# Two more chunks of a sparse layer sent through sorted pairs, with element-wise work moved between engines and the instruction order searched again

## The edit

1. Chunks 2 and 3 of the first run become a sorted stage; the dense jobs fall from six to four.
2. `ln_scale` moves from DVE to ACT, with GpSimd making its bias; `f_wu` and `rec_half` move from DVE to ACT; `s_w` moves from DVE to GpSimd, and its halving of a bias is done once, in `w_split`.
3. The tables of lengths, the offsets and the sets of dense jobs that use tanh (`ATTENDS`), two pairs of banks (`DOUBLED`) or an early drain (`DRAINS`) are new; `place()` may now pick among pieces that are ready within `NEAR` of the first; `w_split` waits in the plan for blocks of F1.

```diff
-SPARSE = [('S2', (0, 1))]
+SPARSE = [("S1", (2, 3)), ("S2", (0, 1))]
-ATTENDS = (1, 2, 3, 4)
+ATTENDS = (1, 2)
 EARLY = (0,)
-DOUBLED = (5,)
-DRAINS = (3, 5)
+DOUBLED = (3,)
+DRAINS = (1, 3)
...
-            [(("w_split", q), [("wg",)]) for q in range(4)]]
+            [(("w_split", q), [("wg",), ("f_up", 3 * q + 2)]) for q in range(4)]]
...
-REST = -80
+REST = -150
 FAVOUR = dict(
...
+NEAR = dict(PE=0.14, ACT=0.29, POOL=0.17, DVE=0.22, SP=0.06)
...
-            soon = min(at for at, _ in heads)
+            soon = min(at for at, _ in heads) + NEAR[e]
...
+            def ln_scale(stage, c):                      # ACT
+                act.wait_ge(ln_rs, nth("ln_rstd", stage, c))
+                for t in range(c * TI, (c + 1) * TI):
+                    last = nc.scalar.activation(n_tm[:, t, :], x[:, t, :], ACT.Identity, bias=minus[:, t:t + 1], scale=rstd[:, t:t + 1])
+                last.then_inc(ln_nrm, 1)
+            def f_wu(n):                                 # ACT
...
+                nc.scalar.activation(wcur[:, n % 2, 1, :], w_all[:, bass.ds(v + F0, F0)], ACT.Copy).then_inc(f_wup, 1)
+            def rec_half(c, k):                          # ACT
...
+                nc.scalar.activation(tanh, tanh, ACT.Copy, bias=0.5, scale=0.5).then_inc(rec_half_done, 1)
...
-                nc.gpsimd.tensor_tensor(r, r, const[:, C_POW:C_POW + TI], ALU.pow).then_inc(ln_rs, 1)
+                link(nc.gpsimd.tensor_tensor(r, r, const[:, C_POW:C_POW + TI], ALU.pow))
+                m = minus[:, c * TI:(c + 1) * TI]
+                link(nc.gpsimd.tensor_tensor(m, mv[:, c * TI:(c + 1) * TI, 0], r, ALU.mult))
+                nc.gpsimd.tensor_tensor(m, none[:, :], m, ALU.subtract).then_inc(ln_rs, 1)
...
+            def s_w(m):                                  # GpSimd
...
+                for b, v in enumerate(values):
+                    last = nc.gpsimd.tensor_tensor(scur[:, m % 2, b, :], w_hi_all[:, bass.ds(v, SW)], w_lo_all[:, bass.ds(v, SW)], ALU.add)
+                last.then_inc(s_wd, 1)
...
-            def ln_scale(stage, c):                      # DVE
...
-                    last = ts(n_tm[:, t, :], x[:, t, :], mv[:, t, 0:1], rstd[:, t:t + 1], ALU.subtract, ALU.mult)
...
-            def f_wu(n):                                 # DVE
...
-                nc.vector.tensor_copy(wcur[:, n % 2, 1, :], w_all[:, bass.ds(begins[m][i] + F0, F0)]).then_inc(f_wup, 1)
...
-            def s_w(m):                                  # DVE
...
-                    last = tt(scur[:, m % 2, b, :], w_hi_all[:, bass.ds(v, SW)], w_lo_all[:, bass.ds(v, SW)], ALU.add)
-                link(last)
-                ts(scur[:, m % 2, 0:many, 2 * P + 2], scur[:, m % 2, 0:many, 2 * P], 0.5, None, ALU.mult).then_inc(s_wd, 1)
```

More of the change, by code:

```diff
@@ L107 @@
               rec_project=.9, rec_down=1.75, g_logits=1.4, route_turn=.5, g_gate=.76, g_up=.76, g_down=.88,
[L108 to L112, removed]
-               att_pv_out=.38, att_turn_out=.27, s_exp=.3, s_wout=.6, s_xcopy=.6, s_tanh=1.7, s_yout=.6)
@@ L114 @@
[L114 to L118, removed]
+              g_turn=.5, att_qk=1.1, att_v=.7, att_max=.6, att_shift=0.33, att_exp=.6,
@@ new lines @@
+              att_pv=.8, att_gather=.5, att_turn=0.25, att_out=.3,
+              s_logits=1.2, s_count=.8, s_wturn=.5, s_b2=1.2, s_xturn=.5, s_gate=.89, s_up=.89, s_down=.89)
+ACT_LEN = dict(ln_scale=1.25, ln_hi=.6, ln_copy=.6, f_gap=.25, f_xcopy=.6, f_silu=.6, f_wg=.65, rec_half=.55, f_wu=.65, rec_gates=.65, rec_keep=.55, g_exp=.3, route_out=0.95,
+               g_silu=.69, g_tanh=1.36, g_sum=.6, att_qk_hi=.6, att_exp_out=.85,
+               att_pv_out=.38, att_turn_out=.27, s_exp=.3, s_wout=.6, s_xcopy=.6, s_tanh=1.7, s_yout=.6)
@@ new lines @@
+POOL_LEN = dict(ln_rstd=1.9, pool_setup=2.5, vpad_clear=1.2, f_scatter=2.53, f_gather=2.53, g_weigh=1.4, bo_add=1.4, s_scatter=2.53, s_gather=2.53, s_w=3.2)
+DVE_LEN = dict(setup=2.1, ln_stats=1.25, ln_lo=.69, f_lg=.2, f_top=.66, f_index=1.65,
+               f_hot=.6, f_gates=.2, f_base=1.1, f_pos=1.3, f_blocks=.9, f_mul=.69, f_yout=.69, f_comb=0.85,
+               rec_value=.8, rec_input=.75, rec_scan=1.35, rec_add=.7, w_split=2.2, wa_split=2.2, aug_split=5.2,
+               g_sigmoid=0.95, g_groups=1.45, g_choose=1.35, g_top=1.45, g_places=.5, g_weights=1.7,
@@ L119 @@
                g_scale=.75, g_mul=.75, g_add=.69, att_qk_split=.75, att_v_out=.56,
                att_max_out=1.1, att_shift_out=.43, att_norm=.6, att_add=.25,
-               s_sigmoid=.6, s_groups=1.7, s_choose=1.6, s_top=2.5, s_hot=1.3, s_base=1.3, s_pos=2.2, s_blocks=2.1,
-               s_weights=1.8, s_badd=.69, s_w=1.7, s_scale=.95, s_mul=.95, s_comb=.78)
+               s_sigmoid=1.5, s_groups=1.7, s_choose=1.6, s_top=2.5, s_hot=1.3, s_base=1.3, s_pos=2.2, s_blocks=2.1,
+               s_weights=1.8, s_badd=.69, s_scale=1.0, s_mul=1.0, s_comb=1.05)
@@ L126 @@
 HOP = .25
-LANDING = dict(s_zero=15., s_scatter=1.3, s_load=2.9, s_store=2.4, s_gather=1.5, f_scatter=1.3, f_load=2.9, f_store=2.4, f_gather=1.5, g_wbc=3.1, g_wTm=2.5, route_out=2.5, wa_in=5., aug_in=4.)
+LANDING = dict(s_zero=15., s_scatter=2.53, s_load=2.9, s_store=2.4, s_gather=2.53, f_scatter=2.53, f_load=2.9, f_store=2.4, f_gather=2.53, g_wbc=3.1, g_wTm=2.5, route_out=0.95, wa_in=5., aug_in=4.)
 BEGINS = dict(x0=6.5, x1=7.5, x2=9., x3=10., consts=4., smalls=16., wf=32., wg=50., zeros0=10., zeros1=36.)
@@ new lines @@
+    dense={0: -40, 1: -15, 2: -81, 3: -10},
+    weigh={0: 18, 1: 53, 2: -80},
+    hidden={0: 20, 1: 36, 2: 28, 3: 41},
+    blocks={0: 119, 1: 64},
+    gates={0: -1, 1: 22},
+    send={0: -80, 1: 20},
+    fetch={1: -154},
+    f_send={0: 163, 1: 80, 2: 10, 3: -20},
+    f_fetch={0: -150, 1: -66, 2: -11, 3: -20},
+    f_blocks={0: 25, 1: -150, 2: 3, 3: 54},
+    f_gates={0: 152, 1: -10, 2: -31, 3: 9},
+    f_route={0: 79, 1: -150, 2: 150},
+    recur={0: 80, 1: -5, 2: 21, 3: 17},
+    route={0: 19, 1: -20, 2: 6, 3: -10},
@@ new lines @@
+    ends={0: 39, 2: -11},
+    scores={0: 43, 1: 40, 2: -20, 3: -21},
+    heads={0: 95, 1: 36, 2: -150, 3: 36},
+    keys={0: 80, 1: 37, 2: -18, 3: -26},
+    softmax={0: 150, 2: 1, 3: -150},
+    places={0: -41, 1: 10},
+    shares={0: -10, 1: -67},
+    norm={('F1', 0): -61, ('F1', 2): -8, ('F1', 3): -164, ('F2', 0): -44, ('F2', 1): 5, ('F2', 2): -31, ('A', 0): -15, ('A', 1): 86, ('A', 2): -6, ('A', 3): -40, ('G1', 0): -15, ('G1', 1): -10, ('G2', 2): -31, ('G2', 3): 20, ('S1', 2): -20, ('S1', 3): -20, ('S2', 0): -34, ('S2', 1): 150, ('B', 2): 3, ('B', 3): 6},
@@ L483 @@
+    splits={0: -69, 1: -150, 2: 10, 3: 150},
 )
+NEAR = dict(PE=0.14, ACT=0.29, POOL=0.17, DVE=0.22, SP=0.06)
 def part_of(piece):
@@ L713, in build @@
         rstd = sb("rstd", [P, CH * TI])
+        minus = sb("minus", [P, CH * TI])
+        none = sb("none", [P, TI])
         mpad = sb("mpad", [P, SEQ // P, P])
@@ L1277, in f_wg @@
                 i = n - f_blocks_of(m)[0]
-                if i == 0:
+                if m not in begins:
                     begins[m] = block_begins(act, mybir.EngineType.Activation, m)
@@ L1282, in f_wg @@
                 nc.scalar.activation(wcur[:, n % 2, 0, :], w_all[:, bass.ds(begins[m][i], F0)], ACT.Copy).then_inc(f_wgate, 1)
+            def f_wu(n):
+                m = f_group_of(n)
+                if m not in begins:
+                    begins[m] = block_begins(act, mybir.EngineType.Activation, m)
+                if n >= 2:
+                    act.wait_ge(f_umm, n - 1)
+                v = begins[m][n - f_blocks_of(m)[0]]
+                nc.scalar.activation(wcur[:, n % 2, 1, :], w_all[:, bass.ds(v + F0, F0)], ACT.Copy).then_inc(f_wup, 1)
             def f_silu(n):
@@ L1302, in rec_keep @@
                 nc.scalar.activation(out, tanh, ACT.Copy, bias=0.5, scale=-0.5).then_inc(rec_kept, 1)
+            def rec_half(c, k):
+                act.wait_ge(rec_sig, nth("rec_gates", c, k + 1))
+                tanh = (r_g, r_both[EH - P:P, :])[k]
+                nc.scalar.activation(tanh, tanh, ACT.Copy, bias=0.5, scale=0.5).then_inc(rec_half_done, 1)
             def g_exp(j):
@@ L1411, in s_yout @@
                 nc.scalar.activation(yb[:, m % YB, 0:w, :], pc[:, 0:w * D].rearrange("p (b d) -> p b d", b=w), ACT.Copy).then_inc(s_you, 1)
-            mine = dict(s_exp=s_exp, s_wout=s_wout, s_xcopy=s_xcopy, s_tanh=s_tanh, s_yout=s_yout, ln_copy=ln_copy, ln_hi=ln_hi_part, f_gap=f_gap, f_xcopy=f_xcopy, f_silu=f_silu, f_wg=f_wg, rec_gates=rec_gates,
-                        rec_keep=rec_keep,
+            mine = dict(s_exp=s_exp, s_wout=s_wout, s_xcopy=s_xcopy, s_tanh=s_tanh, s_yout=s_yout, ln_scale=ln_scale, ln_copy=ln_copy, ln_hi=ln_hi_part, f_gap=f_gap, f_xcopy=f_xcopy, f_silu=f_silu, f_wg=f_wg, f_wu=f_wu, rec_gates=rec_gates,
+                        rec_keep=rec_keep, rec_half=rec_half,
                         g_exp=g_exp, route_out=route_out, g_silu=g_silu, g_tanh=g_tanh, g_sum=g_sum,
@@ L1441, in ln_rstd @@
```

(50 more changed lines are left out.)

## The computation

```python
x = x + 0.5 * _L0_ffn_ref(_ln(x), ...)     # F1: 8 experts, top 2, hidden 512
x = x + _L0_attn_ref(_ln(x), ...)          # A:  gated recurrence over the tokens, 192 channels
x = x + 0.5 * _L0_ffn_ref(_ln(x), ...)     # F2: as F1
x = x + 0.5 * _L1_ffn_ref(_ln(x), ...)     # first run of the second layer's experts
x = x + _L1_attn_ref(_ln(x), ...)          # 16 heads of 8, causal, within a sequence
x = x + 0.5 * _L1_ffn_ref(_ln(x), ...)     # second run of the same experts

def _L1_ffn_ref(x, Wg, W1, b1, W2, b2, W3, b3):      # 16 experts, 4 groups, hidden 128
    s = sigmoid(x @ Wg.T)
    # the 2 best groups of 4, then the 4 best experts in them; weights w = 2.5 * s / sum(s)
    for e in range(16):
        we = sum(weights * (indices == e))           # 0 for 12 of the 16
        h = silu(x @ W1[e].T + b1[e]) * (x @ W3[e].T + b3[e])
        y = y + (h @ W2[e].T + b2[e]) * we[:, None]
    return y
```

## Where the time went without the edit

| | before |
|---|---|
| median of 3 runs | 903.43 us (902.79 to 906.99) |
| the profiled execution's own time | 904.54 us |
| its span in the profile | 902.7 us |
| TensorE matmul (PE) busy | 823.8 us, 91% |
| weight load (PEld) busy | 650.7 us, 72% |
| VectorE (DVE) busy | 621.1 us, 69% |
| ScalarE (ACT) busy | 385.1 us, 43% |
| GpSimd (POOL) busy | 352.8 us, 39% |
| mean granted TensorE clock | 0.991 |

### One profiled run, no edit

The page is one execution under the profiler, slowest core; times in us unless marked ns, Lnnn a source line. Parts: engine busy times, 40 slices in busy tenths (PEclk is TensorE's granted clock), DMA queues, the critical chain, the costliest instruction groups (busy, mean ns, idle before and its releaser), DMA issues.

```text
span 902.7 us, 16953 instructions
## 1 busy us (share of the span) xinstructions
PE 823.8 (91%) x5798; PEld 650.7 (72%) x5798; DVE 621.1 (69%) x1697; ACT 385.1 (43%) x673; POOL 352.8 (39%) x350
## 2 busy tenths in 40 slices
PE   3279998999999899999899999999999999999797
PEld 2179997898889898787556657666566688765464
DVE  6454447772877267635999786776996699888852
ACT  1024434432534245432345545455443476754322
POOL 2670034037402570333762232213268500077663
PEclk9999999999999999999999999999999999999999
DMA  9934121014202321322321212111111232143151
GB/s 311 366 103 123 49 68 46 19 34 120 60 13 63 103 80 27 121 70 73 90 71 36 84 38 60 53 44 36 36 59 42 77 90 84 56 138 100 55 172 56
DMA packets 77290, 75.05 MB, mean 83 GB/s; under 512 B 6836, under 2 KB 60372, under 8 KB 77208
## 3 DMA queue, kind: packets, MB, share of 16 engines
q1 hardware_dynamic: 64808, 58.02, 20.9%
q0 software_dynamic: 6144, 12.60, 4.8%
q10 hardware_dynamic: 6256, 3.36, 1.3%
HBM read 52.72 MB, written 21.23 MB: 82 GB/s over the span
## 4 chain that ended last, share of the span: by engine, by line
PE 61%; DVE 17%; POOL 8%; issue 7%; DMA 4%; ACT 2%; DVEq 0%; SPq 0%; POOLq 0%; ACTq 0%
PE pu L980 6%; PE py L1008 6%; PE py L1070 6%; PE pg L980 5%; POOL yk L1473 4%; POOL sorted_x L1462 4%; PE pexp L1140 2%; PE pmax L1115 2%; PE pg L909 2%; PE pmax L1117 2%; PE pexp L1142 2%; PE pu L909 2%; PE pc L1155 2%; PE pg L911 2%; PE pg L910 2%
## 5 line engine op out<-in xcount | busy, mean ns | idle before, releaser
L1486 POOL TENSOR_TENSOR hid<-hid,wbc 128x512 f32<-128x512 f32 x96 | 123.6, 1291 | 209.1 <-DVE hid L1800 185.4
L1688 DVE TENSOR_TENSOR f_hid<-pu,f_gt 128x512 f32<-128x512 f32 x92 | 63.3, 688 | 88.2 <-PE pu L980 74.4
L1288 ACT ACTIVATE f_gt<-pg 128x512 f32<-128x512 f32 x92 | 54.9, 597 | 145.6 <-PE pg L980 145.5
L980 PE MATMUL pu<-xT,w_room 128*128 128x128 f32 x736 | 100.1, 280 | 3.5 <-DVE f_hid L1688 3.0
L980 PE MATMUL pg<-xT,w_room 128*128 128x128 f32 x736 | 100.3, 280 | 0.7 <-ACT xT L1271 0.7
L1008 PE MATMUL py<-wf,f_hid 128*128 x736 | 97.8, 276 | 2.3 <-DVE yb L1695 2.2
L980 PEld LDWEIGHTS pu<-xT,w_room 128*128 128x128 f32 x736 | 91.6, 195 | 8.0 <-issue 7.3
L980 PEld LDWEIGHTS pg<-xT,w_room 128*128 128x128 f32 x736 | 92.2, 196 | 4.5 <-issue 2.6
L1473 POOL DMA_INDIRECT yk<-sorted_y,slots x64 | 63.2, 987 | 80.3 <-DMA sorted_y<-yb 62.5
L1008 PEld LDWEIGHTS py<-wf,f_hid 128*128 128x128 f32 x736 | 90.1, 192 | 3.9 <-issue 3.2
L1462 POOL DMA_INDIRECT sorted_x<-n_tm,slots x64 | 65.0, 1016 | 56.5 <-DVE slots L1656 38.0
(11 more groups left out here) (319 smaller groups left out, 1739.1 us busy)
## 6 DMA issues: line engine op xcount, KB each, us to landing
wbc<-w_scr SPq DMA_DIRECT2D x96, 256.0 KB, 3.2
xb<-sorted_x SPq DMA_DIRECT2D x31, 256.0 KB, 3.0
wf<-in_wf SPq DMA_DIRECT2D x8, 768.0 KB, 13.6
sorted_y<-yb SPq DMA_DIRECT2D x20, 256.0 KB, 2.4
sorted_x<-mpad ACTq DMA_DIRECT2D x2, 1472.0 KB, 24.7
sorted_s<-yb SPq DMA_DIRECT2D x11, 256.0 KB, 2.3
w_in<-in_wg SPq DMA_DIRECT2D x4, 512.0 KB, 11.1
sorted_x<-mpad SPq DMA_DIRECT2D x1, 1536.0 KB, 8.5
```

The source lines that it names most:

```text
L980: last = nc.tensor.matmul(bank[:, f * P:(f + 1) * P], wcur[:, n % 2, k, f * P:(f + 1) * P], of_block(n), start=True, stop=True)
L1288: nc.scalar.activation(f_gt[:, n % 2, :], pg[0][:, :], ACT.Silu).then_inc(f_silud, 1)
L1486: nc.gpsimd.tensor_tensor(hid[:, n % 4, :], hid[:, n % 4, :], wbc[:, n % 4, :], ALU.mult).then_inc(weighted, 1)
L1688: tt(f_hid[:, n % (FLAG + 1), :], pu[0][:, :], f_gt[:, n % 2, :], ALU.mult).then_inc(f_muld, 1)
```

## On the chip

Run time went down by 1.6%.

The kernel after takes 892.35 us (median of 4 runs, 886.02 to 892.92), the kernel before 903.11 us beside it; the ratio is 0.984, 95% interval 0.980 to 0.988. By that ratio it is faster by 1.6%, 14 us; the two medians are 10.8 us apart. Forecast were 41 us. Its profiled execution took 892.38 us, with a span of 890.6 us.

The account below looks back on a forecast made before the run.

Parts of the forecast that it names:

- 2.66 us busy each, 85 us for 32: Dense passes of the removed chunks: priced from the kernel's end at 2.66 us of TensorE each, 85 us for 32.
- The 47 blocks of the new stage, read at 45.5 us: Added second sorted stage: its 47 blocks were to cost TensorE 45.5 us, 52 us with logits, counts and b2 product.
- the 4 us of logits: Removed dense chunks: about 4 us of logits and transposes were to go with the passes, 89 us off in all.
- the 6.5 us of the new stage's smaller parts: New sorted stage: logits, counts and the b2 product, which bring its blocks' 45.5 us to 52 us.
- Net 37 to 40 us off TensorE: Whole kernel: 89 us of TensorE work removed against 52 us added by the new stage, net 37 to 40 us.
- The moves off VectorE: 3 us: Scaling, weight copies and sums leave VectorE, off the path almost everywhere; shorter handovers in dense and attention stretches give 3 us.
- It just fits: Chunks 2 and 3 before attention: some 150 us of routing, scatter, blocks and gather, covered by about 170 us of TensorE work.
- Less dense work to fill attention's gaps: Attention after the change: less dense work fills its gaps; no separate price, the net was kept at 41 us.
- Its case for the other side, 910 us: TensorE waits through 63 us of scatter and gather, attention lacks filler: all 40 us and more lost; slower given 0.04.

## Review

### Why the prediction missed: the removed passes were priced where they stood alone

The kernel became faster, by 14 us by the ratio (10.8 us by the medians) of the 41 us that were forecast.

- **The step that failed: "2.66 us busy each, 85 us for 32".** The prediction took TensorE's work for the sum, because TensorE was never idle from 480 to 640 us, and it read the price of a dense pass (one expert on 512 tokens) at the end of the kernel, where almost only dense passes run. The 32 passes that the change removes did not run there. They ran from 521 to 696 us, under the attention of chunks 0 and 1. From 480 to 640 us the kernel before did 120 score matmuls (attention's queries by keys) and 29 dense passes in 160 us; the kernel after does 116 score matmuls and no pass in 126 us. The passes cost 30 us there, 1.0 us each (1.1 us over just the 32). Alone, too, the price was a little high: the 51.9 us that it was read from hold about 3 us of filler and transposes. With nearly all TensorE work of the 32 passes left out of the kernel before, 74 us, it was 1.1% slower than before (0.7 to 1.5%). Pricing these passes at 2.66 us, where they cost 1.0 us in place, is the main cause of the small gain.
- **The sum at these prices.** The passes give back 32 to 35 us and not 85. The 47 blocks of the new stage, read at 45.5 us, cost some 38 us among attention (an estimate: 64 us from 519 to 583 us, less 26 us for the 24 score matmuls in them). With the 4 us of logits, the 6.5 us of the new stage's smaller parts and the 3 us of the moves kept as forecast, the sum comes to some 907 us, and 892 were measured. So the wrong price accounts for more than the whole miss, and some 15 us came from elsewhere. The moves and the newly searched order are the candidates; no run separates them. Both kernels start the last score matmul at 798.0 us, and the 12.1 us by which the spans differ show behind it: 9.4 us less TensorE work left, 2.7 us less idle time.
- **What took the place of the passes.** In the kernel after, 585 to 711 us, TensorE is idle for 12 us, runs 19 us of filler (matmuls whose results nobody reads), and is granted a clock of 0.86, against idle 0, and 0.99, from 480 to 640 us before. The low level of 1.2 GHz thus covers about 28% of those 126 us. With the passes emptied in the kernel before, the clock was 0.60 from 520 to 640 us while TensorE was busy 111 of 120 us with attention's small matmuls, and four score matmuls took 0.69 us in place of 0.45 us. The Trainium skill, "TensorE: Matmul & The Clock Gate", section "Part 1: The HAM clock gate", has the clock go by how busy TensorE has been, with the low level as the default. The traces agree that work brings the clock back (wide matmuls put behind attention's pieces took the stretch from 0.86 to 0.99), but the busy share of the profile does not tell it: TensorE was 93% busy at 0.60.
- **How much of the loss is clock.** 84 wide matmuls put behind attention's pieces, some 21 us of work (an estimate from 2.5 us for ten in a row), brought the stretch back to a clock of 0.99 and cost nothing: 892.6 us against 892.35 us. So the low clock was worth at most those 21 us, some of which filled idle time. A second reading: the kernel after had one execution at a mean clock of 0.986 and 886.0 us among three at 0.975 to 0.977 and some 892.4 us; by that slope the 0.016 of clock between the two kernels are about 9 us. Besides, TensorE was waiting or filled: from 440 us to the end, idle time went from 24.2 to 30.8 us and filler from 14.1 to 24.1 us, 17 us together (some of the filler's growth being the slower clock itself).
- **"Net 37 to 40 us off TensorE".** Without filler, busy time fell from 783.8 to 758.0 us, 26 us, at the lower clock. With the clock back at 0.988 it was about 748 us (812.3 less 43.7 of filler and 21 us of the added matmuls), 36 us. As a count of work the term was near; as a forecast of time it was wrong, since this work was not what set the time under attention.
- **"The moves off VectorE: 3 us".** Its size stays open. With the four moves from VectorE to ScalarE and GpSimd undone and all else kept the kernel took 920.8 us, 28 us more than after and 1.8% more than before. That is an upper bound, as the order was fitted to the moves: 17.5 of the 28 us arise before the first score matmul, and there the kernel before, with the same pieces on VectorE, was as early as the kernel after (465.3 and 466.5 us). What the moves do in the old kernel, and the sorted stage under an order searched for it alone, were not tried.
- **"It just fits": borne out.** The scatter and gather of chunks 2 and 3 were covered. With half of both left out the kernel ended at a ratio of 0.980 in place of 0.984, a difference within the intervals.
- **"Less dense work to fill attention's gaps".** The prediction named this cause, but put no price on it in its sum. Its case for the other side, 910 us, had attention short of filler together with TensorE waiting through scatter and gather; the first happened, the second did not.

### What to carry to other kernels

Price work that is to be removed, and work that is to be added, in the window in which it runs, beside what it runs with: count both kinds of work in that window and in one that has only the partner. A pass that fills another stage's waits is worth the difference, here 1.0 us and not 2.66 us, and on TensorE it may be holding the clock as well. A TensorE that is never idle does not show that its work sets the time: it may be filled with such passes. Before taking wide matmuls out of a stretch of small ones, ask what will run there instead, and look for savings where almost only the wide work runs (here the last 63 us of the kernel before).

### What the runs showed of the hardware

- The clock fell with TensorE 93% busy: with the wide matmuls gone, 520 to 640 us had 111 us of busy time, no wait longer than 0.8 us, and a granted clock of 0.60. With one 512-column matmul behind each of attention's pieces it was 0.99 in the comparable stretch of the other kernel.
- The executions of one kernel differ in the mean clock, and in time with it: of the kernel after three ran 892.3 to 892.9 us at a mean clock of 0.975 to 0.977, and one 886.0 us at 0.986. A hundredth of clock went with 6 us; with the dense passes emptied, over 909 to 920 us, with 7 us.
- GpSimd's sum of 128x260 elements took 737 ns, VectorE's 444 ns; scaling 128x128 took 482 ns on ScalarE and 378 ns on VectorE. No run shows the longer instructions costing time: with the moves undone the kernel was 28 us slower.
